# Two-layer gated network on one core: second-layer embeddings moved to GpSimd, scatter of sorted rows paced, expert stretch placed later

**Profiler page.** How to read it: one execution, slowest core, us unless ns; L and a number is a source line. 1 busy time by engine, 2 the same in 40 slices (tenths; PEclk the granted TensorE clock), 3 DMA queues, 4 the chain that set the end, 5 groups by cost and what they waited for, 6 DMA issues and landing times.

```text
span 1515.4 us, 16091 instructions
## 1 busy us (share of the span) xinstructions
PE 1003.4 (66%) x5318; PEld 535.5 (35%) x5318; DVE 914.8 (60%) x1426; ACT 652.1 (43%) x966; POOL 544.2 (36%) x548
## 2 busy tenths in 40 slices
PE   5352377787777125277541579999977787778784
PEld 5121144444444012132210127888623232323231
DVE  6640577656565236988831465666577676767771
ACT  3210254555445032145420454344446565656574
POOL 6377125767663242661167030000224040404210
PEclk9865678989889555578665779999978888888898
DMA  8512434565643525413121344666343333333300
GB/s 260 197 51 77 126 91 118 153 162 139 167 125 112 67 53 72 65 34 43 25 63 53 46 98 147 204 197 193 108 72 53 54 56 51 56 51 57 64 16 14
DMA packets 90764, 143.57 MB, mean 95 GB/s; under 512 B 17721, under 2 KB 48058, under 8 KB 90682
## 3 DMA queue, kind: packets, MB, share of 16 engines
q1 hardware_dynamic: 82010, 124.97, 35.3%
q0 software_dynamic: 8192, 16.79, 4.4%
q10 hardware_dynamic: 480, 0.79, 0.4%
HBM read 58.17 MB, written 40.37 MB: 65 GB/s over the span
## 4 chain that ended last, share of the span: by engine, by line
PE 26%; DVE 10%; ACT 8%; DMA 6%; issue 6%; another core or an unknown queue 6%; SPq 3%; POOL 1%; ACTq 0%; DVEq 0%; POOLq 0%
PE PS L911 7%; ACT P L978 5%; PE PS L870 4%; PE PS L930 4%; DMA KS<-MAG 4%; SPq L484 3%; PE PS L888 3%; DVE MX L1682 3%; PE PS L850 3%; PE PS L834 2%; PE PS L668 1%; PE PS L673 1%; DMA YG<-Y0D,POS 1%; ACT MAG L978 1%
## 5 line engine op out<-in xcount | busy, mean ns | idle before, releaser
L1682 DVE TENSOR_REDUCE MX<-PS 128x2 f32<-128x1024 f32 x256 | 306.3, 1222 | 189.7 <-PE PS L850 123.0
L978 ACT ACTIVATE P<-PS 128x1024 f32<-128x1024 f32 x256 | 262.3, 1025 | 262.8 <-PE PS L888 177.2
L888 PE MATMUL PS<-QS,KS 64*128 64x512 f32 x512 | 130.0, 504 | 146.0 <-ACT P L978 84.5
L850 PE MATMUL PS<-KS,QS 62*128 62x512 f32 x512 | 144.9, 564 | 64.0 <-DVE MX L1682 40.7
L1276 POOL DMA_INDIRECT A<-Y1D,POS x64 | 74.1, 1158 | 279.2 <-DMA Y1D<-YE 186.9
L870 PE MATMUL PS<-P,V 128*32 128x512 f32 x1024 | 162.0, 710 | 0.1
L850 PEld LDWEIGHTS PS<-KS,QS 62*128 62x128 f32 x512 | 55.6, 214 | 214.7 <-issue 102.2
L888 PEld LDWEIGHTS PS<-QS,KS 64*128 64x128 f32 x512 | 56.2, 215 | 199.2 <-ACT P L978 120.9
L1302 POOL TENSOR_TENSOR MAG<-MAG,EH 128x1024 f32<-128x1024 f32 x7 | 16.5, 2356 | 277.2 <-ACT MAG L978 277.1
L911 PE MATMUL PS<-XRH,WH 128*128 128x512 f32 (+1 forms) x276 | 104.8, 422 | 0.0
L767 PE MATMUL PS<-XST,WB 128*128 128x512 f32 x184 | 99.7, 684 | 0.0
(11 more groups left out here) (212 smaller groups left out, 1842.8 us busy)
## 6 DMA issues: line engine op xcount, KB each, us to landing
WH<-W1SD SPq DMA_DIRECT2D x23, 704.0 KB, 4.7
WS<-WD SPq DMA_DIRECT2D x64, 200.0 KB, 4.2
QS<-EH SPq DMA_DIRECT2D x64, 128.0 KB
KS<-EH SPq DMA_DIRECT2D x60, 128.0 KB
WB<-in_wb SPq DMA_DIRECT2D x23, 322.0 KB, 2.9
XS<-XS0D SPq DMA_DIRECT2D x23, 256.0 KB, 4.1
Y0D<-YE SPq DMA_DIRECT2D x23, 256.0 KB, 4.2
XS<-XS1D SPq DMA_DIRECT2D x23, 256.0 KB, 4.1
```

What stands on the lines that cost most here:

```text
L850: signal(pe.matmul(PS[:, s % 4, :], QS[rows, u % 3, hp, 128 * t:128 * t + 128], KS[rows, u % 3, hp, :], start=True, stop=True), "ms")
L888: signal(pe.matmul(PS[:, 4 + s % 2, :], KS[rows, u % 3, hp, 128 * k:128 * k + 128], QS[rows, u % 3, hp, :], start=True, stop=True), "st")
L978: act.activation(*a, **k).then_inc(sem[name], 1)
L1682: go("mx", dve.tensor_reduce(MX[:, u % 2, t].rearrange("p (o h) -> p o h", o=2)[:, :, hp], PS[:, s % 4 - 1:s % 4 + 1, :], AX.X, ALU.max))
```

**Timings so far.**

| what | value |
|---|---|
| time, median of 3 runs | 1522.78 us (1521.34 to 1527.52) |
| time of the profiled execution | 1517.4 us |
| its span | 1515.4 us |
| mean granted TensorE clock | 0.803 of full speed |
| busy over the span: TensorE matmul | 1003.4 us (66%) |
| VectorE | 914.8 us (60%) |
| ScalarE | 652.1 us (43%) |
| GpSimd | 544.2 us (36%) |
| attention of layer two begins at about | 640 us |
| expert stretch | about 913 to 1083 us |

**Reference program.**

```python
# layer 2, xn = layernorm(x)
q, k, v = heads(xn @ wq.T), heads(xn @ wk.T), heads(xn @ wv.T)     # 16 heads of 8
q_mag, k_mag = softplus(q), softplus(k)
q_embed = [q_mag * cos(qp), q_mag * sin(qp)]                       # qp: position x frequency
k_embed = [k_mag * cos(kp), k_mag * sin(kp)]                       # kp: the same with a bias of the head
attn = softmax(q_embed @ k_embed.T / sqrt(8))
s = (attn @ v) @ wo.T
# experts: 8, top 2, hidden width 352, on the same xn (rms-normed)
out = sum_e gates[t, e] * (silu(h @ w1[e]) * (h @ w3[e])) @ w2[e]
x = x + s * silu(out)
```

**Change tried.** The query half of `mag` and the low part of `hilo` go from VectorE to GpSimd for batches 1 to 7. The 64 sends are spread over 64 slots, one DMA in each instead of two, and each waits until the row maximum of an earlier slot is there. The expert stretch begins at slot 130 instead of 92. Routing still begins at slot 50 (`7 * 6 + 8`). The table of shifts `MOVED1` has new values for all engines and gets one for SyncE.

```diff
--- before.py
+++ after.py
@@ -58,8 +58,10 @@
 TAIL_AT = {0: 0, 1: 1, 2: 2, 4: 3, 5: 4, 6: 5, 7: 6, 8: 7}
 ROUTE_PARTS = 7
 LEAD = 20
-ROUTE_AT = 50
-BLOCKS_AT = 92
+STEP1 = 6
+ROUTE_AT = 7 * STEP1 + 8
+SEND_AT = ROUTE_AT + ROUTE_PARTS + 1
+BLOCKS_AT = SEND_AT + 72
 
 
 
@@ -114,7 +116,7 @@
 
 
 
-MOVED1 = {'DVE': {'norm_first': -0.3, 'hilo': 1.6, 'logitsev_first': 0.4, 'mix1': 1, 'sum_first': -3, 'mix_first': -3.0, 'stats_first': -1.5, 'mag_first': -1}, 'POOL': {'stats_first': 1, 'send_first': -2.5}, 'ACT': {'qkev_first': 0.6, 'sum1': 1.5, 'sum_first': -3}, 'PE': {'wo_first': -1.8, 'qk': 0.1, 'qk_first': 0.6}}
+MOVED1 = {'DVE': {'norm_first': -1.8, 'hilo': 2.2, 'mix1': 1.1, 'sum_first': -3.1, 'mix_first': -3.0, 'stats_first': -2.5, 'mag_first': -1, 'hilo_first': -0.9, 'mag': 0.2, 'sum': 3, 'logitsev': 1.5, 'minus': 0.7, 'mix': -1.5, 'mix1_first': -5, 'max_first': -3.5, 'norm': -0.7}, 'POOL': {'stats_first': -0.5, 'mag': 1.3, 'hilo_first': -0.6, 'hilo': -0.4, 'get1': -0.9, 'send_first': 1, 'get_first': -2.9, 'send': -1.4, 'get': 0.1}, 'ACT': {'qkev_first': 0.7, 'sum1': 2.0, 'sum_first': -2.2, 'ln': 0.5, 'vev_first': 0.9, 'ln_first': -1.5, 'exp_first': 0.4, 'sum': 1.5, 'oe': 0.1, 'sum1_first': 2, 'route': 0.1}, 'PE': {'qk_first': 0.6, 'max_first': -0.4, 'norm': -1.9, 'turn': 0.1, 'logits_first': 0.1, 'route': 1, 'v_first': 0.3, 'qk': 0.6}, 'SP': {'mix1_first': 2.3, 'minus_first': 4.5, 'stack_first': -1.5, 'mix1': 2.6, 'minus': 3.4, 'stack': -1}}
 
 
 def plan1(engine):
@@ -135,7 +137,7 @@
         put(at + 10, ("hilo", b))
 
     for b in range(1, B):
-        at = 1 if b == 1 else 6 * b - 1
+        at = 1 if b == 1 else STEP1 * b - 1
         put(at, ("sum", b))
         put(at + 1, ("mix", b), ("stats", b))
         if b + 1 < B:
@@ -144,8 +146,8 @@
         put(at + 4, ("logits", b), ("logitsev", b))
     for n in range(ROUTE_PARTS):
         put(ROUTE_AT + n, ("route", n))
-    for g in range(TILES):
-        put(ROUTE_AT + ROUTE_PARTS + 1 + g, ("send", g))
+    for n in range(2 * TILES):
+        put(SEND_AT + n, ("send", n))
     embed(6, 1)
     put(5, ("v", 1), ("vev", 1))
     put(16, ("stack", 2))
@@ -254,11 +256,11 @@
         "xi_sq qk_free init_a lexp qkv_sb wexp h3g h3l th sqs0 xit split_hi gth "
         "lexp1 xrh sexp soft ex oe th1 y1ev gth1",
     "GpSimd":
-        "prod rstd xi rstd0 x1_b split_lo pstep wsub weven wpv0 wpv1 rstd1 emb_k init_p",
+        "prod rstd xi rstd0 x1_b split_lo pstep wsub weven wpv0 wpv1 rstd1 emb_k emb_q lo init_p",
     "VectorE":
         "init_v stats xn xi_raw prod_v wsub_v weven_v wpv0_v wpv1_v S_sb wmax0 wmax1 wsum wout0 wout1 "
         "lsub hot eb pos gw gused lused gg lc a yev x1 h0 s_done gsum x0 step "
-        "stats1 xn1 h lsub1 hot1 eb1 pos1 gw1 emb_q hi lo mx m2 fused ot gsum1 out",
+        "stats1 xn1 h lsub1 hot1 eb1 pos1 gw1 emb_q0 hi lo0 mx m2 fused ot gsum1 out",
     "the last reader of a shared bank":
         "aux_free one_free",
     "DMA":
@@ -422,6 +424,9 @@
             eng.wait_ge(sem["one_full"], SHARED[use] + 1)
             return PS[:, 7, :], sem["one_free"]
 
+        def lo_done(eng, b):
+            eng.wait_ge(*((sem["lo"], b) if b else (sem["lo0"], 1)))
+
         def made(eng, what, b, each, done=None):
             n = (b if b < EARLY else b - EARLY) * each + (each if done is None else done)
             eng.wait_ge(sem[what + ("_v" if b < EARLY else "")], n)
@@ -584,7 +589,7 @@
                 if u >= 3:
                     sp.wait_ge(sem["pv"], 8 * (u - 2))
                 for part, src in (("hi", EH), ("lo", MAG)):
-                    sp.wait_ge(sem[part], b + 1)
+                    lo_done(sp, b) if part == "lo" else sp.wait_ge(sem["hi"], b + 1)
                     for dst, at, low in ((QS, 0, (0, 0, 1)), (KS, 2, (0, 1, 0))):
                         if u == 0 and dst is KS:
                             continue
@@ -1138,7 +1143,7 @@
             def first_keys():
 
                 for part, src in (("hi", EH), ("lo", MAG)):
-                    act.wait_ge(sem[part], 1)
+                    act.wait_ge(sem["lo0" if part == "lo" else "hi"], 1)
                     for r in range(3):
                         if (r == 1) == (part == "lo"):
                             for par in range(2):
@@ -1287,20 +1292,27 @@
                 elif what == "stats":
                     scales(*a)
                 elif what == "send":
-                    g = a[0]
-                    if g == 0:
+                    n = a[0]
+                    g, k = divmod(n, 2)
+                    if n == 0:
                         pool.wait_ge(sem["pos1"], 2)
-                    for k in range(2):
-                        pool.indirect_dma_start(XS1D, bass.IndirectOffsetOnAxis(POS[1][:, k, g:g + 1], 0), XN[:, g, :],
-                                                None).then_inc(sem["sent1"], 16)
+                    pool.wait_ge(sem["mx"], SEND_AT + n - 2)
+                    pool.indirect_dma_start(XS1D, bass.IndirectOffsetOnAxis(POS[1][:, k, g:g + 1], 0), XN[:, g, :],
+                                            None).then_inc(sem["sent1"], 16)
                 elif what == "mag":
                     b = a[0]
                     if b == 0:
                         continue
-                    pool.wait_ge(sem["soft"], 2 * b + 1)
-                    mag, rel = MAG[:, 2:4], EH[:, 2:4]
-                    go("pstep", pool.tensor_tensor(mag, mag, rel, ALU.add))
-                    go("emb_k", pool.tensor_tensor(mag, mag, TRIG[:, 2:4], ALU.mult))
+                    for which in (1, 0):
+                        pool.wait_ge(sem["soft"], 2 * b + 2 - which)
+                        mag, rel = MAG[:, 2 * which:2 * which + 2], EH[:, 2 * which:2 * which + 2]
+                        trig = TRIG[:, 2:4] if which else bc(TRIG[:, 0], [128, 2, T], 1)
+                        go("pstep", pool.tensor_tensor(mag, mag, rel, ALU.add))
+                        go(("emb_q", "emb_k")[which], pool.tensor_tensor(mag, mag, trig, ALU.mult))
+                elif what == "hilo" and a[0]:
+                    b = a[0]
+                    pool.wait_ge(sem["hi"], b + 1)
+                    go("lo", pool.tensor_tensor(MAG[:], MAG[:], EH[:], ALU.subtract))
                 elif what == "get1":
                     b = a[0]
                     if b == 0:
@@ -1600,15 +1612,14 @@
                     expert_out(*a)
             layer0_over(dve)
 
-            def embed(b):
-                if b == 0:
-                    dve.wait_ge(sem["soft"], 1)
-                    step(dve.tensor_tensor(MAG[:, 2:4], MAG[:, 2:4], EH[:, 2:4], ALU.add))
-                    step(dve.tensor_tensor(MAG[:, 2:4], MAG[:, 2:4], TRIG[:, 2:4], ALU.mult))
-                dve.wait_ge(sem["soft"], 2 * b + 2)
+            def embed():
+                dve.wait_ge(sem["soft"], 1)
+                step(dve.tensor_tensor(MAG[:, 2:4], MAG[:, 2:4], EH[:, 2:4], ALU.add))
+                step(dve.tensor_tensor(MAG[:, 2:4], MAG[:, 2:4], TRIG[:, 2:4], ALU.mult))
+                dve.wait_ge(sem["soft"], 2)
                 mag, rel = MAG[:, 0:2], EH[:, 0:2]
                 step(dve.tensor_tensor(mag, mag, rel, ALU.add))
-                go("emb_q", dve.tensor_tensor(mag, mag, bc(TRIG[:, 0], [128, 2, T], 1), ALU.mult))
+                go("emb_q0", dve.tensor_tensor(mag, mag, bc(TRIG[:, 0], [128, 2, T], 1), ALU.mult))
 
             def prod(q):
                 m = FCH[q % NCH][1]
@@ -1658,19 +1669,23 @@
                 elif what == "route":
                     if a[0] == 0:
                         dve.wait_ge(sem["h"], B)
+                        dve.wait_ge(sem["one_free"], 1 + max(SHARED["logits", b] for b in range(B)))
                         step(dve.reciprocal(RAT[:], SCALES[:, 0]))
                         step(dve.tensor_tensor(RAT[:], RAT[:], SCALES[:, 1], ALU.mult))
                     route(1, RT1, 1.0, *a)
-                elif what == "mag":
-                    embed(*a)
+                elif what == "mag" and a[0] == 0:
+                    embed()
                 elif what == "hilo":
                     b = a[0]
-                    dve.wait_ge(sem["emb_q"], b + 1)
                     if b:
+                        dve.wait_ge(sem["emb_q"], b)
                         dve.wait_ge(sem["emb_k"], b)
+                    else:
+                        dve.wait_ge(sem["emb_q0"], 1)
                     go("hi", dve.tensor_copy(EH[:].bitcast(F32R), MAG[:]))
-                    dve.wait_ge(sem["hi"], b + 1)
-                    go("lo", dve.tensor_tensor(MAG[:], MAG[:], EH[:], ALU.subtract))
+                    if b == 0:
+                        dve.wait_ge(sem["hi"], 1)
+                        go("lo0", dve.tensor_tensor(MAG[:], MAG[:], EH[:], ALU.subtract))
                 elif what == "max":
                     u, i = a
                     s = STEPS * u + i
```

**Forecast.** The prediction took layer two to be mostly bound by the alternation of TensorE, VectorE and ScalarE in each slot, except during the burst of sends. Its sum was 1523 - 50 - 15 - 10 = 1448 us, range 1410 to 1485.

**After the run.** New time over old: 0.9557, so faster.

The changed kernel takes 1455.91 us, the median of 4 runs (1455.02 to 1461.02), against 1524.53 us on the same chip for the kernel before. The ratio is 0.9557, 95% interval 0.9526 to 0.9588: 69 us less. A second measurement on another chip gave 0.9619 (0.9553 to 0.9685).

A forecast was written before the change was run, and what follows sets the result against it.

The forecast's parts named there:

- The stall: Layer two, 760 to 840 us, during GpSimd's 64 back-to-back sends: 65 us of stall less 15 us, 50 us saved.
- paced sends disturbing their slots: Slots of layer two that each hold one send: 15 us left for this, taken off the 65 us stall.
- the sends starve the other engines: Layer two from 762 us: GpSimd's burst of sends is taken to be what nearly stops the other engines.
- one send a slot: Layer two's sends: spreading them one to each slot takes the burst away; 50 us saved with it.
- The wait ahead of the expert stretch: Expert stretch waiting for last sends and sorted-row load, 6.17 us on the chain: should go, about 15 us.
- The relief of VectorE: Seven batches: VectorE loses 37 us of multiply and low part, GpSimd's stack DMAs start later; net gain 10 us.
- The slower case: Single sends stall like the burst, 65 us stay, GpSimd's chain adds 8 us per seven batches: about 1580 us; slower 0.06.

**Why the prediction was right.**

The forecast was 1448 us, in a range of 1410 to 1485; 1455.9 was measured. Its direction and its main cause were right, one of its three terms had the wrong sign, one was given back later, and the new orders were not priced.

**Main cause.** The gain is the removal of a stall of TensorE that 64 indirect DMAs of GpSimd caused when they followed each other every 1.26 us. Eight softmax activations that lay beside them took 82.0 us before and 13.3 us after: 68.7 us, where the two medians are 68.6 us apart. With the sends alone put back the changed kernel took 1507.95 us (ratio to the kernel before, 1511.78 us on that chip, 0.9959). The kernel before with nothing changed but the pacing and the later expert stretch took 1449.64 us (0.9582), as good as the whole change (0.9557). And with the pacing wait replaced by a small product of GpSimd, which puts the sends 2.15 us apart and ties them to no other engine, the changed kernel took 1463.78 us (0.9633).

**The stall was priced at 50 us; it was 68.7.** The step counted 65 us of stall, from two windows of 40 us in which ScalarE executed 9 and 2 instructions against 29 in an ordinary one, and then took off 15 us for paced sends disturbing their slots. That deduction was mis-sized. The next 16 activations, also beside paced sends, took 42.6 us against 38.7 before, and only 36.5 us in the kernel with the pacing and the later stretch alone. With the sends 2.15 us apart the eight activations also took 13.3 us. What does still cost is the one longer run: ten sends in a row from 829 to 842 us show up with three waits, 7.9 us together, in the chain of the changed kernel.

```profile
834.85 1.86 another core or an unknown queue
...
836.75 2.12 another core or an unknown queue
...
839.91 3.92 another core or an unknown queue
```

**That the sends starve the other engines was right, though it was only a guess from their coming together.** What is starved is TensorE: its matmuls are signalled up to 31 us after their recorded start (783.10 to 814.24), some 2.6 to 3.8 us for each transpose or score product, while VectorE and ScalarE run at their usual durations and merely wait for it. It is not the bytes: with rows of a quarter of the size the kernel took 1506.38 us against 1507.95 with full rows on the same chip. It is not GpSimd's load: with a product of 0.83 us between the sends GpSimd was busy 34.14 of 40 us and no stall came. It is how closely a long run of sends follows: the "one send a slot" of the prediction was in fact uneven, with half of the distances still at 1.26 to 1.29 us, but in short runs. What in the chip connects a close run of such DMAs with the matmuls was not settled.

**The wait ahead of the expert stretch, 15 us.** The step said that the expert blocks waited for the last sends and the load of sorted rows, and that this would go. The wait went. Before, the chain passed through the last sends and the load of the rows, to 912.72 us:

```profile
898.42 2.02 POOL XS1D L1294
900.75 5.79 DMA XS1D<-XN,POS
906.55 6.17 DMA XS<-XS1D
```

After, the chain into the stretch runs through attention's products and activations up to 928 us, and the stretch of activations 64 to 112, which contains the expert blocks, is 13.4 us shorter. But the step left out what the later place moves. Activations 112 to 255 took 331.6 us instead of 313.3. Work that waits for expert results moved behind activation 112: before, the gathers of three of the eight batches had begun by then, after only those of one, 2.6 us ahead of it. The kernel with only the pacing and the later stretch shows the same (329.7 us). So this term came to nothing in the sum: 13.4 us gained and 18.3 us paid. That the moved gathers and sums are what is paid for was read from their places in the trace and not tested alone.

**The relief of VectorE, 10 us gained.** The sign of this step was wrong. With the query half and the low parts back on VectorE, and all else as changed, the kernel took 1436.51 us, a ratio of 0.9497 against 0.9557 and 0.9619 for the changed kernel on two chips: the move cost some 9 to 18 us, and a gain of 10 us is excluded by the interval (0.9442 to 0.9552, where 0.962 would be needed). The step took VectorE's busy time for worth something, but attention is not bound by it. Most of VectorE's idle time ahead of its row-maximum reductions is spent waiting for TensorE (140.6 of 174.4 us after):

```profile
L1697 DVE TENSOR_REDUCE MX<-PS 128x2 f32<-128x1024 f32 x256 | 306.4, 1222 | 174.4 <-PE PS L855 140.6 <-remote 15.5 <-issue 12.8
```

And it priced the longer way through GpSimd too low: two halves one after the other at 2.37 + 2.38 us each, then a low part of 4.55 us instead of 2.29 us, all ahead of the DMAs that the next unit's products wait for. TensorE waited 12.0 us for those DMAs with the move and 6.5 us without it.

**The new orders, not priced.** The prediction gave the new table of shifts no term. Two runs on one chip that differ by it and by one more wait in the routing, both with paced sends and with the embeddings left on VectorE, took 1449.64 and 1436.51 us: some 13 us gained. The loss from the moved embeddings hides this in the changed kernel.

**The sum.** 50 + 15 + 10 us was forecast, 69 us came. The main term was too small by 19 us, and the other two, 25 us together, should have been nothing or less. The errors nearly cancelled. That the forecast time came within 8 us is luck; that the time fell by about this much for this reason is not.

**The slower case** named in the prediction, each single send stalling the others as in the burst, did not come: 64 sends at 2.15 us (put apart by a small product of GpSimd) left the eight activations at 13.3 us.

**What to carry to other kernels.**

When all engines but GpSimd fall silent while it issues indirect DMAs one after the other, put distance between the DMAs before looking for a dependency: 2.15 us instead of 1.26 us was enough here, by other work of GpSimd between them, and so was a wait on something that advances once a slot, which broke them into short runs. Placing them further apart in program order does little if no wait holds them: without one the kernel ran at 0.9944 of the time before, against 0.9557. And work taken off an engine that mostly waits is no gain, while work put at half speed onto the way to a needed transfer is a loss.

**What the runs showed of the hardware that I had not expected.**

- A run of indirect DMAs from GpSimd slows TensorE, while the DMAs themselves keep their pace. The Trainium skill, "SBUF — State Buffer", section "Who interferes with whom", says that a DMA never contends with a compute engine. Here a transpose or a score product took 2.6 to 3.8 us while such DMAs came every 1.26 us, and with 128 instead of 512 bytes a row the kernel was no faster (1506.38 us against 1507.95), so the measurement decides. The runs do not show that SBUF is the place where they meet.
- The effect needs a run of them: six or so passed before the first late signal, runs of five left the slots as they were, and after the last one TensorE took some 9 us to recover (835 to 844 us).
- The first layer of both kernels looks alike, untouched by the change. While its 64 sends run (73 to 157 us after, 70 to 155 us before), single matmuls start up to 2.8 us apart, and VectorE is busy for 0.57 and 4.20 of 60 us. Before and after:

```profile
100.00:160.00 60.00, 17.45 (x64) 7.44 (x64) 0.57 (x1) 1.73 (x5) 42.34 (x43) 0.50 0.19 65
```

```profile
100.00:160.00 60.00, 16.26 (x56) 5.98 (x57) 4.20 (x6) 1.73 (x5) 43.99 (x46) 0.50 0.20 67
```

No run spaced these sends, so whether they are the cause there, and what spacing them would give, is open.
